# A Mamba scan with a mixture of experts: the steps beside the scan get slots of their own on each engine

## What was changed

The two tables with common delays go. Each step now has its own slot on each engine (`X_PE`, `X_ACT`, `X_DVE`...), counted from the start of its own sequence, so that -8 is slot 24 of the turn before and 47 is slot 15 of the turn after; `due` turns that into the turn at hand. The prologue and the epilogue become turns in which nothing else is due. Beside this:

- The norms' roots are made on ScalarE as exp(-0.5 ln(v)), in slots 15 and 25; GpSimd keeps the shifts, two small instructions in slot 15 and two in slot 31.
- `exponents()` loads, right behind each Silu, Gelu and Sigmoid, the table that holds both Exp and Ln. A turn has 10 table loads where it had 14.
- `xc` becomes `conv_out` with six planes: half 1 of the convolution has two places in turn.
- B and C are sent apart, each with its slot in SyncE's order.
- Among the moved slots: Exp, Ln and `step_sizes` of half 1 one slot earlier (4, 5 and 7), Exp and Ln of half 0 both in slot 27, the second matmul of `project_dt` for half 1 in slot 1, the second convolution from VectorE's slot 7 to 10 with TensorE's Z step behind it in TensorE's slot 8, G both in TensorE's slot 7, the first of the two `turn_m` in slot 11, the read of the first in VectorE's slot 14, `weights` in ScalarE's slot 28.

```diff
-        xc = sb("xc", [P, J, L])
+        conv_out = sb("conv_out", [P, J + JH, L])
...
         def turns(eng, turn):
-            turn(0, 0, True, False)
-            turn(1, 1, True, True)
+            for b in (-2, -1, 0, 1):
+                turn(b, b % 2)
             with eng.Fori(1, B // 2 - 1) as it:
-                turn(it * 2, 0, True, True)
-                turn(it * 2 + 1, 1, True, True)
-            turn(B - 2, 0, True, True)
-            turn(B - 1, 1, False, True)
+                turn(it * 2, 0)
+                turn(it * 2 + 1, 1)
+            for b in (B - 2, B - 1, B, B + 1):
+                turn(b, b % 2)
+
+        def due(b, h, at, s):
+            away = at // NS
+            if at % NS != s or isinstance(b, int) and not 0 <= b - away < B:
+                return None
+            return b - away, (h - away) % 2
...
+        def conv_plane(h, j):
+            return JH + j if j < JH else (j - JH if h == 0 else J - JH + j)
+
+        def conv_half(h, hf):
+            return conv_out[:, conv_plane(h, JH * hf):conv_plane(h, JH * hf) + JH, :]
...
-            def turn(b, h, prep, post):
-                if not (isinstance(b, int) and b == 0):
-                    spread(b, h, 3)
-                if prep:
-                    if not isinstance(b, int) or b + 2 < B:
-                        load_x(b + 2)
-                    store_bc(b + 1, 1 - h)
-                    spread(b + 1, 1 - h, 0)
-                    spread(b + 1, 1 - h, 1)
-                if post:
-                    store_rows(b - 1)
-                if prep:
-                    spread(b + 1, 1 - h, 2)
-                if post:
-                    store_counts(b - 1, 1 - h)
-                    store_out(b - 1)
-
-            load_x(1)
-            store_bc(0, 0)
-            for c in range(CH):
-                spread(0, 0, c)
+            def turn(b, h):
+                for s in range(NS):
+                    to = due(b, h, LOAD_X, s)
+                    if to and not (isinstance(to[0], int) and to[0] == 0):
+                        load_x(to[0])
+                    to = due(b, h, STORE_BC, s)
+                    if to:
+                        store_bc(*to)
+                    for c in range(CH):
+                        to = due(b, h, SPREAD_B[c], s)
+                        if to:
+                            spread_b(*to, c)
+                    to = due(b, h, STORE_ROWS, s)
+                    if to:
+                        store_rows(to[0])
+                    to = due(b, h, STORE_COUNTS, s)
+                    if to:
+                        store_counts(*to)
+                    to = due(b, h, STORE_OUT, s)
+                    if to and not (isinstance(to[0], int) and to[0] == B - 1):
+                        store_out(to[0])
+                    for c in range(CH):
+                        to = due(b, h, SPREAD_C[c], s)
+                        if to:
+                            spread_c(*to, c)
...
-            def scales_x(k):
-                wait_apart(pool, ln0, 3 * k + 2)
-                pool.tensor_scalar(rstd[:, 0, :].unsqueeze(2), mv[:, 0, :, 1:2], EPS, None, ALU.add)\
-                    .then_inc(scales0_ready, 1)
-                pool.tensor_scalar(rstd[:, 1, :].unsqueeze(2), mv[:, 0, :, 1:2], 1.0 + EPS, EPS * EPS,
-                                   ALU.mult, ALU.add).then_inc(scales0_ready, 1)
-                pool.tensor_scalar(keep[:, :].unsqueeze(2), mv[:, 0, :, 0:1], -1.0, None, ALU.mult)\
-                    .then_inc(scales0_ready, 1)
-                pool.wait_ge(scales0_ready, 6 * k + 2)
-                pool.tensor_tensor(rstd[:, 0:2, :], rstd[:, 0:2, :],
-                                   minus_half[:, :].rearrange("p (a i) -> p a i", a=2), ALU.pow)\
-                    .then_inc(scales0_ready, 1)
-                pool.wait_ge(scales0_ready, 6 * k + 4)
+            def shift_x(k):
+                wait_apart(pool, moments0, 2 * k + 2)
+                pool.tensor_scalar(less_mean[:, 0, :].unsqueeze(2), mv[:, 0, :, 0:1], -1.0, None, ALU.mult)\
+                    .then_inc(shift0_ready, 1)
+                wait_apart(pool, scales0_ready, 3 * k + 2)
+                pool.wait_ge(shift0_ready, 2 * k + 1)
                 pool.tensor_tensor(shift[:, 0:2, :], rstd[:, 0:2, :],
-                                   keep[:, :].unsqueeze(1).broadcast_to([P, 2, NT]), ALU.mult)\
-                    .then_inc(scales0_ready, 1)
-                wait_apart(pool, scales0_ready, 6 * k + 5)
-                pool.tensor_scalar(keep[:, :], rstd[:, 0, :], 1.0, None, ALU.add).then_inc(scales0_ready, 1)
-
-            def scales_x1(k):
-                wait_apart(pool, ln2, 3 * k + 2)
-                pool.tensor_scalar(rstd[:, 2, :].unsqueeze(2), mv[:, 1, :, 1:2], EPS, None, ALU.add)\
-                    .then_inc(scales2_ready, 1)
-                wait_apart(pool, scales2_ready, 4 * k + 1)
-                pool.tensor_scalar(shift[:, 2, :].unsqueeze(2), mv[:, 1, :, 0:1], -1.0, None, ALU.mult)\
-                    .then_inc(scales2_ready, 1)
-                pool.tensor_tensor(rstd[:, 2, :], rstd[:, 2, :], minus_half[:, 0:NT], ALU.pow)\
-                    .then_inc(scales2_ready, 1)
-                pool.wait_ge(scales2_ready, 4 * k + 3)
-                pool.tensor_tensor(shift[:, 2, :], shift[:, 2, :], rstd[:, 2, :], ALU.mult)\
-                    .then_inc(scales2_ready, 1)
+                                   less_mean[:, 0, :].unsqueeze(1).broadcast_to([P, 2, NT]), ALU.mult)\
+                    .then_inc(shift0_ready, 1)
+
+            def shift_x1(k):
+                wait_apart(pool, moments2, 2 * k + 2)
+                pool.tensor_scalar(less_mean[:, 1, :].unsqueeze(2), mv[:, 1, :, 0:1], -1.0, None, ALU.mult)\
+                    .then_inc(shift2_ready, 1)
...
+            def exponents():
+                act.preload_act_table_set("natural_log_exp_and_others")
...
+            def scales_x(p):
+                act.wait_ge(moments0, 2 * p + 2)
+                act.activation(rstd[:, 0, :].unsqueeze(2), mv[:, 0, :, 1:2], ACT.Ln, bias=eps[:, 0:1])
+                act.activation(rstd[:, 1, :].unsqueeze(2), mv[:, 0, :, 1:2], ACT.Ln, bias=eps[:, 1:2],
+                               scale=1.0 + EPS).then_inc(scales0_ready, 1)
+                act.wait_ge(scales0_ready, 3 * p + 1)
+                act.activation(rstd[:, 0:2, :], rstd[:, 0:2, :], ACT.Exp, scale=-0.5).then_inc(scales0_ready, 1)
+                act.wait_ge(scales0_ready, 3 * p + 2)
+                act.activation(keep[:, :], rstd[:, 0, :], ACT.Identity, bias=1.0).then_inc(scales0_ready, 1)
+
+            def scales_x1(q):
+                act.wait_ge(moments2, 2 * q + 2)
+                act.activation(rstd[:, 2, :].unsqueeze(2), mv[:, 1, :, 1:2], ACT.Ln, bias=eps[:, 0:1])\
+                    .then_inc(scales2_ready, 1)
+                act.wait_ge(scales2_ready, 2 * q + 1)
+                act.activation(rstd[:, 2, :], rstd[:, 2, :], ACT.Exp, scale=-0.5).then_inc(scales2_ready, 1)
...
-            def begin_conv(p, j):
+            def begin_conv(p, h, j):
                 act.wait_ge(prep_full, p * PREP_USES + PREP_X[j] + 1)
-                if j % JH == 0:
-                    hf = j // JH
-                    wait(act, summed, (p - 1) * NS + hf * N + 1)
-                    wait(act, dt_ready, 4 * p - 4 + 2 * hf + 1)
-                act.activation(xc[:, j, :], prbank, ACT.Identity, bias=cb_sb[:, j:j + 1],
+                if j == 0:
+                    wait(act, summed, (p - 1) * NS + 1)
+                    wait(act, dt_ready, 4 * (p - 1) + 1)
+                if j == JH:
+                    wait(act, summed, (p - 2) * NS + N + 1)
+                    wait(act, dt_ready, 4 * (p - 2) + 3)
+                act.activation(conv_out[:, conv_plane(h, j), :], prbank, ACT.Identity, bias=cb_sb[:, j:j + 1],
...
+            def silu_x(p, h):
+                act.wait_ge(prep_read, p * PREP_USES + max(PREP_X) + 1)
+                both = conv_out[:, JH * h:JH * h + J, :]
+                act.activation(both, both, ACT.Silu).then_inc(xc_ready, 1)
+                exponents()
...
             def silu_z(p, h):
                 act.wait_ge(prep_read, p * PREP_USES + max(PREP_Z) + 1)
                 act.activation(sz[h][:, :, :], sz[h][:, :, :], ACT.Silu).then_inc(z_ready, 1)
+                exponents()
...
-MOMENTS0 = 20
-SCALES0 = 29
-SIZES = (28, 8)
-INPUTS = (29, 9)
-MOMENTS2 = 15
-SCALES2 = 15
-NORM2 = 15
-T_AT = (2, 3)
-X_AT = (4, 5, 18, 19)
-Z_AT = (6, 12, 13, 15)
-SKIP_AT = (30, 13)
-SILU_X = 21
-SILU_Z = 29
-SILU_HID = 24
-S_AT = 23
-D_AT = (24, 25, 0, 0)
-SOFT_AT = ((26, 27), (1, 6))
-Y_AT = (2, 3, 4, 5)
-M_AT = (5, 6)
-G_AT = (7, 8)
-V_AT = (10, 12)
-MT_AT = (13, 13)
-XT_AT = (16, 16)
-R_AT = 17
-ROUTER_EXP = 18
-SG_AT = (18, 19, 20, 22)
-SU_AT = (25, 26, 27, 28)
-WEIGHTS = 29
-CHOOSE = 25
-C_AT = 31
-DN_AT = (29, 30)
+LOAD_X, MOMENTS0, SCALES0, SHIFT0 = -64, -41, -39, -33
+NORM0, SUM_X = -32, -14
```

(23 more changed lines are left out.)

619 lines of the change are left out of this document (324 added, 295 removed).

## The program it belongs to

```python
x = x + attn(layernorm(x))        # attn: selective scan (Mamba), GELU, GLU, + its input
x = x + ffn(layernorm(x))         # 64 routed experts, top 8, capacity 128, and a shared one

# attn: xn = LN(x)*g+b; xp, z = split(xn @ in_proj_w.T)
# xc = silu(causal conv of 4 taps over xp); dt, Bm, Cm = split(xc @ x_proj_w.T)
# dt = softplus(dt @ dt_proj_w.T + b)
# for each of 16 states n: h = exp(dt*A_n)*h + dt*xc*Bm_n along the 512 tokens; y += h*Cm_n
# m = gelu(((y + xc*D) * silu(z)) @ out_proj_w.T); m[:256]*sigmoid(m[256:]) after glu_w
# ffn: shared = (silu(gate)*up) @ down * sigmoid(gate); softmax over 64, top 8, rank in expert
```

## Where the time went without the edit

| | |
|---|---|
| median of 3 runs | 4615.25 us (4614.28 to 4615.42) |
| span of the profiled execution | 4617.3 us |
| PE, DVE, ACT, POOL busy over the span | 3632.1, 3829.4, 3280.2, 4074.0 us |
| first dt x (start of the turns) | at 90.1 us |
| last dt x, half 1 of turn 31 | at 4094.1 us |
| two turns in the middle | 127.8 us each |

### Its profile

One profiled execution on the slowest core, in us unless ns is written; L12 is line 12 of the kernel. 1 busy time (PEld: TensorE's weight loads), 2 busy tenths in 40 slices (PEclk: granted clock), 3 DMA queues, 4 the chain that ended last, 5 costly groups with the idle time before them and its releaser, 6 DMA issues.

```text
span 4617.3 us, 56113 instructions
## 1 busy us (share of the span) xinstructions
PE 3632.1 (79%) x16000; PEld 2285.9 (50%) x16000; DVE 3829.4 (83%) x3990; ACT 3280.2 (71%) x4895; POOL 4074.0 (88%) x2223
## 2 busy tenths in 40 slices
PE   3588888888888888888888888888888888876465
PEld 1354555555545555555555545554555454553344
DVE  2899989898989988889989999888989899882433
ACT  3687778787777877878777777787877778772111
POOL 3999999999999999999999999999999999991576
PEclk7798999899999989999989999999989999988666
DMA  3222222222222222222222222222222221220665
GB/s 121 87 75 74 79 80 99 95 99 99 94 100 75 72 66 94 96 98 100 99 95 99 75 72 72 88 99 95 99 99 94 100 75 71 74 77 17 173 158 131
DMA packets 147381, 423.30 MB, mean 92 GB/s; under 512 B 15520, under 2 KB 98656, under 8 KB 113776
## 3 DMA queue, kind: packets, MB, share of 16 engines
q1 hardware_dynamic: 123504, 362.73, 21.3%
q0 software_dynamic: 23552, 56.64, 6.5%
HBM read 333.17 MB, written 52.59 MB: 84 GB/s over the span
## 4 chain that ended last, share of the span: by engine, by line
POOL 39%; issue 22%; DVE 19%; PE 9%; ACT 8%; DMA 2%; POOLq 0%; DVEq 0%; ACTq 0%; SPq 0%
POOL hs L377 19%; POOL hs L386 13%; DVE ps L1165 9%; ACT ps L537 3%; DVE hs L1165 3%; PE ps L884 2%; DVE hs L1175 2%; PE ps L814 2%; DVE xc L1069 2%; POOL dtu L433 2%; PE ps L858 1%; POOL hs L473 1%; POOL rstd L399 1%; DVE xn L1090 1%; ACT L537 1%
## 5 line engine op out<-in xcount | busy, mean ns | idle before, releaser
L377 POOL TENSOR_TENSOR hs<-dtu,b_all 128x1024 f32<-128x1024 f32 x1024 | 2409.4, 2373 | 3.4
L537 ACT ACTIVATE ps<-dt,neg_a 128x512 f32<-128x512 f32 x2048 | 1327.2, 682 | 290.0 <-DVE hs L1175 146.5
L814 PEld LDWEIGHTS ps<-ident,hs 128*128 128x128 f32 x8192 | 1013.9, 151 | 584.9 <-issue 393.3
L1165 DVE TENSOR_TENSOR_SCAN ps<-ps,hs 128x1024 f32<-128x1024 f32 x544 | 1244.2, 2287 | 46.0 <-ACT ps L537 23.8
L814 PE MATMUL ps<-ident,hs 128*128 128x128 f32 x8192 | 1151.4, 290 | 117.3 <-POOL hs L386 75.8
L1165 DVE TENSOR_TENSOR_SCAN hs<-ps,hs 128x1024 f32<-128x1024 f32 x480 | 1088.1, 2278 | 170.2 <-ACT ps L537 147.4
L386 POOL TENSOR_TENSOR hs<-hs,c_all 128x1024 f32<-128x1024 f32 x480 | 1137.0, 2369 | 59.5 <-DVE hs L1165 46.1
L1175 DVE TENSOR_TENSOR hs<-ps,c_all 128x1024 f32<-128x1024 f32 x544 | 665.7, 1224 | 34.4
L924 PE MATMUL ps<-mT,w_sgu 128*128 128x512 f32 x1024 | 522.4, 635 | 12.5 <-DVE hid L1122 9.0
L858 PE MATMUL ps<-xd,w_dt 32*128 32x512 f32 x256 | 185.3, 810 | 234.0 <-ACT dt L609 223.1
L537 ACT ACT_TABLE_LOAD x219 | 281.0, 1283 | 117.3 <-POOL dt L435 113.9
(11 more groups left out here) (127 smaller groups left out, 4448.9 us busy)
## 6 DMA issues: line engine op xcount, KB each, us to landing
b_all<-bc SPq DMA_DIRECT2D x128, 1024.0 KB, 6.0
c_all<-bc SPq DMA_DIRECT2D x128, 1024.0 KB, 7.9
dt<-dtu POOLq DMA_DIRECT2D x64, 512.0 KB, 4.6
table<-rows SPq DMA_DIRECT2D x32, 640.0 KB, 3.8
xin<-x SPq DMA_DIRECT2D x32, 512.0 KB, 3.5
out<-mT SPq DMA_DIRECT2D x32, 512.0 KB, 3.7
c_all<-egu_w SPq DMA_DIRECT2D x64, 256.0 KB, 2.8
c_all<-edown_w SPq DMA_DIRECT2D x64, 128.0 KB, 3.0
```

What stands on the lines that cost most here:

```text
L377: pool.tensor_tensor(ring(h, hf, n), dtu[:, JH * hf:JH * hf + JH, :], b_all[:, n, :].unsqueeze(1).broadcast_to([P, JH, L]), ALU.mult)\
L537: i = act.activation(state_of(n)[:, k, :], dt[:, j, :], ACT.Exp, scale=neg_a[:, j, n:n + 1])
L814: m = pe.matmul(ybank[:, i, k * P:(k + 1) * P], ring(h, hf, n)[:, k, i * P:(i + 1) * P], ident[:, :], start=False, stop=(n == N - 1), is_t ...
L1165: dve.tensor_tensor_scan(inputs if s in ON_POOL else whole, whole, inputs, 0.0, ALU.mult, ALU.add).then_inc(state_ready, 1)
```

## Measured

The edit saved 2.6% of the run time.

The changed kernel takes **4497.85 us** (median of 4 runs, 4485.33 to 4499.42) against 4615.34 us for the kernel before on the same chip: ratio 0.9738, 95% interval 0.9724 to 0.9752, 2.6% faster. The forecast was 4505, its range 4410 to 4590. The total came out almost as forecast, but by luck: the wait for the accumulating DMA was forecast too large, the gain of the first stretch too large by nearly as much, and a small wait for Ln was not forecast.

What follows compares the result with a forecast made beforehand. No engine is full: a 127.8 us turn is GpSimd's work plus some 8 us standing. 127.8 - 5.1 - 3.1 + 4.8 = 124.4; 31.5 x 3.4 = 107, plus 2.6 ahead of the first turn, gave 4505 us, range 4410 to 4590.

Steps and rivals of the forecast that it cites:

- Second stretch, -3.1: Memset releasing half 0's decays ends it: six small instructions of the first norm leave GpSimd's path, 3.1 us less a turn.
- The wait for the accumulating DMA, +4.8: Before dt x of half 0: DMA meets the third C transfer every turn, takes 10.15 us, GpSimd waits 4.8.
- First stretch, -5.1: From that memset to the first product behind x1's norm: 67.8 us becomes 62.7, 5.1 less, between 2.7 and 6.6.
- The turn's start, 0.3: ScalarE's table load moves off the path between memset and decay; the scan also needs GpSimd's input, so 0.3 us.
- The y gate, 1.5: Old half's last sum now stands ahead of half 1's second step-size matmul, so the gate's 1.5 us wait goes.
- The GLU, 2.4: VectorE's waits at the GLU, a scan and the addition of m shrink: 2.4 us, bounded by 0 and 3.9.
- the norm, 0.9: Norm of x1: ScalarE's Ln and Exp plus one GpSimd product take about 1.0 us instead of 1.9, worth 0.9.
- The Z step's new wait: TensorE's Z step in slot 8 must wait for the moved convolution, perhaps for most of a VectorE slot, 4.0 us.
- rival 3: First stretch gains only its sure parts, 2.7 instead of 5.1, TensorE waiting at half rate: 4581 us, chance 0.16.
- The wait for Ln: GpSimd's 2.0 us wait for ScalarE's Ln ahead of half 1's accumulating DMA vanishes, worth nothing more by itself.
- Rival 4: Slower: the accumulating DMA becomes the bound, a wait of 6.2 us plus 2.0 for late issue: 4688 us, chance 0.08.
- Rival 2: Accumulating DMA is only stretched or hardly met: shared evenly it takes 7.4 us, wait 2.0: 4417 us, chance 0.30.

Runs made afterwards that it cites:

- 1: Changed kernel with the third C transfer (and the rows and B transfers behind it) held until half 0's accumulating DMA has landed, the hold: 4435.55 us.
- 3: Changed kernel with the third C transfer put back behind the rows and the B transfers, the rows staying a slot earlier: 4441.88 us.
- 2: Changed kernel with three idle powers (3.3 us) on GpSimd ahead of dt x of half 0, where the six small instructions stood: 4499.82 us.
- e12: Changed kernel with the third C transfer held and fourteen turns in the loop's body, run twice, one jump back: 4357.48 us.
- 8: Changed kernel without the explicit table loads behind Silu, Gelu and Sigmoid (`exponents()` taken out in five places): 4573.28 us.
- 7: Changed kernel with the second step-size matmul of half 1 and its readout back in slot 0 from slot 1: 4528.37 us.
- 4: Changed kernel with TensorE's first Z step moved from its slot 8 to 11: 4503.86 us.
- 6: Changed kernel with half 0's second convolution step earlier (ScalarE's slot 7, VectorE's slot 8): 4501.81 us alone, 4479.54 with the third C transfer held.
- experiment 9: Changed kernel with longer loop bodies: four turns 4476.26 us; with the C transfer held, four 4388.46, fourteen 4357.48. The cited row has the transfer held, two turns.

## Afterwards

### Why the prediction came out right, and where its steps did not

**The clean turn was forecast right.** Take the new wait and the jumps away and 62.6 + 56.8 = 119.4 us are left; the prediction's own terms without its DMA wait are (67.8 - 5.1) + (60.0 - 3.1) = 62.7 + 56.9 = 119.6.

**Second stretch, -3.1: right.** 56.8 us, and GpSimd is busy in 56.55 of them.

**The wait for the accumulating DMA, +4.8: the mechanism right, the size wrong.** It exists, the third C transfer makes it (1, 3), and the lost small instructions had covered it (2). It measured 2.7 us a turn, and holding the transfer gained 62 us, 2.0 a turn. The step that failed is "I take that value", the landing of 10.15 us from the one measured meeting, for every turn. The new chain has 10.91 us for that first meeting again, but 8.99 and 8.64 later:

```profile
197.35 10.91 DMA dt<-dtu
322.47 8.99 DMA dt<-dtu
3932.24 8.64 DMA dt<-dtu
```

and in every second turn, where Ln is 0.9 us late and the C transfer was issued that much ahead, it lands after 6.7 to 7.6 and dt x follows after 6.8 or a little more. The rule by the Trainium skill (DMA: Bandwidth & Descriptors, section Queues, rings and completion order), that the engines go round robin between the queues with work, made 7.4 us and a wait of 2.0. The mean wait lies nearer to that, but the packets do not show the even sharing from which the 2.0 was worked out: the accumulation has none until the C transfer is nearly done (3), as the prediction read it from the earlier trace rows.

**First stretch, -5.1: right in a clean turn, too large on average.** Counted alike from the end of the memset, its mean was 68.2 us before and is 64.5 now: 3.7 less. In turns that do not open the loop's body it went from 67.8 to 63.9, in those that do from 69.0 to 65.5; clean turns of e12 have 62.8. By its parts:
- The turn's start, 0.3: the scan starts 2.6 us behind the memset in a clean turn (1922.98 to 1925.57), against 2.7 before (2011.47 to 2014.20): 0.1 gained. With the skip product moved in front, the loads ahead of it would have made it a loss (8).
- The y gate, 1.5: 1.0 measured (7).
- The GLU, 2.4, and the norm, 0.9: not measured by themselves; the addition of m waits 1.5 us in all where it waited 31.6. The Z step's new wait was named, and came at 3.14 us and at half rate as rival 3 had it. It costs nothing that the two other placements would give back (4, 6), but TensorE stands and is slow there too.
- The wait for Ln "vanishes": not quite, (75.3 - 60.1)/17 = 0.9 us, in half of the turns. As in experiment 6, the granted clock ahead of it is 0.66 to 0.83 in these and 1.00 in the others.
- What is missing in a turn without a jump, 1.1 us, lies behind the Z step. There the sum that follows it still runs at half rate in the changed kernel, and at full rate in e12, and GpSimd waits 3.1 us for it in place of 2.0. These are the sums, in the changed kernel and in e12:

```profile
1999.80 1.91 PE L863 MATMUL ps<-ident,hs 128*128 128x128 f32 x8
```

```profile
2293.09 1.04 PE L865 MATMUL ps<-ident,hs 128*128 128x128 f32 x8
```

Rival 3 gave the first stretch 2.7 instead of 5.1; the 3.7 lie between them, so the average was no nearer to the forecast than to that rival.

**What the forecast did not ask about: the jump.** With each jump back VectorE stands at the turn's start (4.59 us in the row of experiment 9). Before the change it stood there anyway, for the decay: 2.10 us in the turn of the earlier trace rows, which does not begin the body, and in the one that does, in the kernel before:

```profile
1886.08 2.29 DVE L1165 TENSOR_TENSOR_SCAN hs<-ps,hs 128x1024 f32<-128x1024 f32 x1 [3.05 <-ACT ps L537]
```

That is only 0.95 more, and such a turn was 1.2 us longer. In the changed kernel the profile puts the idle time of both kinds of turn down to POOL's input:

```profile
1954.66 2.29 DVE L1200 TENSOR_TENSOR_SCAN hs<-ps,hs 128x1024 f32<-128x1024 f32 x1 [4.03 <-POOL hs L390]
...
2080.61 2.29 DVE L1200 TENSOR_TENSOR_SCAN hs<-ps,hs 128x1024 f32<-128x1024 f32 x1 [4.75 <-POOL hs L390]
```

For the first row that is true: the input began right behind the memset (1952.1) and the scan followed 2.6 us after it. For the second it is not: the memset ended at 2075.2, the input at 2077.6 and the scan began 3.0 us later. That is the jump, less the 2.1 us by which DMA and Ln had made the memset late (1.21 and 0.88 in the rows above). So a wait for the DMA at the end of a turn hides part of the jump into the next. That is why the hold gave 62 us and seven jumps alone 22, and the hold with twelve jumps fewer 140. It does not explain all of it: with the hold the first stretches behind a jump grew by 3.8 us (65.5 to 69.3), and where the rest beyond the 2.1 comes from was not traced.

**The sum.** 119.5 of clean turn (the mean of the 25), 2.7 for the DMA (4.8 forecast), 0.5 for Ln and 1.7 in the first stretch (64.5 against 62.8), of which some 1.1 fall to the 13 turns behind a jump and 0.6 to the others (neither forecast), make 124.4. Two errors of opposite sign and like size cancelled, so that the total agrees is luck. Outside the 31 turns the kernel gained 5.2 us ahead of the first memset (2.6 forecast) and 7.0 behind the last (558.8 to 551.8 us), where the forecast had half a turn's share, 1.7. Rival 4 did not come. Rival 2's wait of 2.0 was nearer than the forecast's, but its 4417 us needed the whole 5.1 of the first stretch as well.

### What to carry to other kernels

Small work that is removed ahead of a wait may have been what hid it: ask what lands there, and which transfer the same event releases. When turns alternate, compare the first turn of a loop's body with the others; an engine that idles for "issue" there pays for the jump, and a longer body is the remedy once nothing else covers it. When a wait moves from one place to another at the same total, as with the Z step, stop moving it and look for what the whole stretch waits on, and at the granted clock behind each wait of TensorE.
